# Fetching the second expert rows of a mixture-of-experts kernel at computed tile numbers, with four token tiles mixed on TensorE

## What was changed

For each pair of token tiles the number of stored result tiles that hold all of its high rows is computed from the running count of expert 7's tokens, and the fetch of the pair waits for that number. The high rows of all 16 token tiles go to a buffer of their own, the memory of the weights of expert slot 0, so that no fetch waits for a mix. Token tiles 1, 4, 7 and 10 are mixed by TensorE, as a sum of three products in PSUM (identity times `x1`, and a diagonal of weights times either row), copied by ScalarE and stored from ScalarE's DMA queue; VectorE mixes the other twelve.

```diff
+PAIR = 2
+MIXED_BY_PE = (1, 4, 7, 10)
...
+            high_rows_of = early("first_slot", [P, 3, 2, KC, F])
...
+        low_buf = (wraw[:, :, :, :].rearrange("p s k f -> p (s k) f"), cxq)
+        high_buf = high_rows_of[:, :, :, :, :].rearrange("p m s k f -> p (m s k) f")
+        wdiag = x1T[:, :, :, :].rearrange("p a k c -> p (a k) c")
+        ps_mix = (ps[0], ps[1])
...
# SyncE
-            with sp.Fori(0, NT) as i:
-                sp.wait_ge(row_ready, i + 1)
-                sp.dma_start(out_rows[ds(i * P, P), :],
-                             x1[:, ds(i, 1), 0:D].rearrange("p a d -> p (a d)")).then_inc(out_stored, 16)
+            for n, i in enumerate(mixed_by_dve):
+                sp.wait_ge(row_ready, n + 1)
+                sp.dma_start(out_rows[i * P:(i + 1) * P, :], x1[:, i, 0:D]).then_inc(out_stored, 16)
...
# GpSimd
             for i in range(NT):
-                fetch(i, 0, fetched_low)
-            wait_alone(pool, yt_stored, table_value(pool, T_TILES, NFULL) * 16)
-            for i in range(NT):
-                pool.wait_ge(low_mixed, i + 1)
-                if i >= FLIGHT:
-                    pool.wait_ge(row_ready, i - FLIGHT + 1)
-                fetch(i, 1, fetched_high[i % FLIGHT])
+                fetch(i, 0, low_buf[i // HALF][:, i % HALF, :], fetched_low)
+            pool.wait_ge(high_known, 1)
+            for g in range(NT // PAIR):
+                tiles = table_value(pool, T_HIGH + PAIR * g + PAIR - 1, NFULL // 2)
+                wait_alone(pool, yt_stored, tiles * 16)
+                for i in range(PAIR * g, PAIR * g + PAIR):
+                    fetch(i, 1, high_buf[:, i, :], fetched_high[g])
...
# ScalarE, behind its last tile
+            for n, i in enumerate(MIXED_BY_PE):
+                act.wait_ge(rows_mixed, n + 1)
+                nc.scalar.activation(x1[:, i, 0:D], ps_mix[n % 2][:, :], ACT.Copy).then_inc(row_moved, 1)
+                act.wait_ge(row_moved, n + 1)
+                act.dma_start(out_rows[i * P:(i + 1) * P, :], x1[:, i, 0:D]).then_inc(out_stored, 16)
...
# VectorE
+            def high_rows_known():
+                h = Chain(dve, dve_h, 5, 0)
+                by_tile = lambda ap: ap.unsqueeze(1).broadcast_to([P, NT, NT])
+                of_tile = lambda ap: ap.unsqueeze(2).broadcast_to([P, NT, NT])
+                h.link(V.tensor_tensor(upto_tile, of_tile(io[:, 0:NT]), by_tile(io[:, 0:NT]), ALU.is_ge))
+                dve.wait_ge(last_counted, 1)
+                h.link(V.tensor_tensor(upto_tile, upto_tile, by_tile(ps_last), ALU.mult))
+                h.link(V.tensor_reduce(small[:, 0, :], upto_tile, AX_X, ALU.add))
+                h.link(V.tensor_tensor(upto_tile, of_tile(small[:, 0, :]), by_tile(rowstep[:, 0:NT]), ALU.is_gt))
+                h.link(V.tensor_reduce(small[:, 1, :], upto_tile, AX_X, ALU.add))
+                V.tensor_scalar(tab[:, T_HIGH:T_HIGH + NT], small[:, 1, :], upto[:, E - 2:E - 1], None,
+                                ALU.add).then_inc(high_known, 1)
+                h.close()
+            def weight_diagonals():
+                for n, i in enumerate(MIXED_BY_PE):
+                    for c in range(2):
+                        V.tensor_scalar(wdiag[:, 2 * n + c, :], ident[:, :], wmix[:, c, i:i + 1], None,
+                                        ALU.mult).then_inc(diag_ready, 1)
...
             tile(1)
             mix_weights()
-            with dve.Fori(2, NFULL) as t:
+            tile(2)
+            high_rows_known()
+            tile(3)
+            dve.wait_ge(mix_ready, 1)
+            weight_diagonals()
+            with dve.Fori(4, NFULL) as t:
                 tile(t)
...
-            with dve.Fori(0, FLIGHT) as s:
-                mix(fetch_buf[0], s, s, 0, low_mixed)
-            for i in range(NT):
-                dve.wait_ge(low_mixed, min(FLIGHT + i, NT))
-                dve.wait_ge(fetched_high[i % FLIGHT], 16 * (i // FLIGHT + 1))
-                mix(fetch_buf[i // FLIGHT], i, i % FLIGHT, 1, row_ready)
-                if i + FLIGHT < NT:
-                    mix(fetch_buf[1], i + FLIGHT, i, 0, low_mixed)
+            def mix_high(n, i):
+                dve.wait_ge(low_mixed, n + 1)
+                dve.wait_ge(fetched_high[i // PAIR], 16 * PAIR)
+                mix(high_buf[:, i, :], i, 1, row_ready)
             dve.wait_ge(fetched_low, 16 * NT)
+            mix_low(mixed_by_dve[0])
+            for n, i in enumerate(mixed_by_dve):
+                if n + 1 < len(mixed_by_dve):
+                    mix_low(mixed_by_dve[n + 1])
+                mix_high(n, i)
...
# TensorE, behind the counts of the attention stage
+            nc.tensor.matmul(ps_last, ones[:, :], selb[:, :, E - 1], start=True, stop=True).then_inc(last_counted, 1)
...
# TensorE, behind its last tile
+            pe.wait_ge(diag_ready, 2 * len(MIXED_BY_PE))
+            pe.wait_ge(fetched_low, 16 * NT)
+            for n, i in enumerate(MIXED_BY_PE):
+                to = ps_mix[n % 2][:, :]
+                if n >= 2:
+                    pe.wait_ge(row_moved, n - 1)
+                nc.tensor.matmul(to, ident[:, :], x1[:, i, 0:D], start=True, stop=False)
+                nc.tensor.matmul(to, wdiag[:, 2 * n, :], low_buf[i // HALF][:, i % HALF, :], start=False, stop=False)
+                pe.wait_ge(fetched_high[i // PAIR], 16 * PAIR)
+                nc.tensor.matmul(to, wdiag[:, 2 * n + 1, :], high_buf[:, i, :], start=False, stop=True).then_inc(rows_mixed, 1)
```

More of the change, by code:

```diff
@@ L41 @@
 WARM_UP = 10
-FLIGHT = 8
-T_PAR, T_WREADY, T_ROW, T_PAD, T_FREE, T_LAST, T_LOW, T_TILES, T_END = 0, 48, 96, 144, 152, 160, 162, 163, 164
+PAIR = 2
+MIXED_BY_PE = (1, 4, 7, 10)
+T_PAR, T_WREADY, T_ROW, T_PAD, T_FREE, T_LAST, T_LOW, T_TILES, T_HIGH, T_END = 0, 48, 96, 144, 152, 160, 162, 163, 164, 180
 MAG_SCALE, MAG_FLOOR = 2.0 ** 20, 1.5 * 2.0 ** 14
@@ L92, in early @@
                 return attention_only.enter_context(nc.sbuf_tensor(name, shape, F32))
-            early("first_slot", [P, 3, 2, KC, F])
+            high_rows_of = early("first_slot", [P, 3, 2, KC, F])
             cT = early("cT", [P, 2, KC, S])
@@ L166, in xattn_moe @@
         magx = mags[:, TB * D:2 * TB * D].rearrange("p (t d) -> p t d", d=D)
-        fetch_buf = (wraw[:, :, :, :].rearrange("p s k f -> p (s k) f"), cxq)
+        HALF = 2 * KC
+        low_buf = (wraw[:, :, :, :].rearrange("p s k f -> p (s k) f"), cxq)
+        high_buf = high_rows_of[:, :, :, :, :].rearrange("p m s k f -> p (m s k) f")
+        wdiag = x1T[:, :, :, :].rearrange("p a k c -> p (a k) c")
+        upto_tile = ahead[:, :, :, :].rearrange("p a e f -> p (a e f)").rearrange("p (i j) -> p i j", j=NT)
         spare = cxq[:, 0:TB, :].rearrange("p t d -> p (t d)")
@@ L180, in xattn_moe @@
         ps_cmax, ps_spread, ps_wr, ps_early = ps_at[0], ps_at[1], ps[7], ps[7][:, 2 * TB * E:2 * TB * E + 1]
+        ps_last = ps[7][:, 0:NT]
+        ps_mix = (ps[0], ps[1])
         def part(b, half):
@@ L230, in xattn_moe @@
         counts_done, pads_ready = sem("counts_done"), sem("pads_ready")
+        last_counted, high_known, dve_h = sem("last_counted"), sem("high_known"), sem("dve_h")
+        diag_ready, rows_mixed, row_moved = sem("diag_ready"), sem("rows_mixed"), sem("row_moved")
         table_ready = sem("table_ready")
@@ L238, in xattn_moe @@
         fetched_low = sem("fetched_low")
-        fetched_high = [sem(f"fetched_high{s}") for s in range(FLIGHT)]
+        fetched_high = [sem(f"fetched_high{g}") for g in range(NT // PAIR)]
         low_mixed, row_ready, out_stored = sem("low_mixed"), sem("row_ready"), sem("out_stored")
@@ L246, in xattn_moe @@
         in_choice, in_slots, dve_t, dve_m = sem("in_choice"), sem("in_slots"), sem("dve_t"), sem("dve_m")
+        mixed_by_dve = [i for i in range(NT) if i not in MIXED_BY_PE]
         def wait_alone(eng, sem_, value):
@@ L442, in _, with fetch @@
             expert(E - 1, 1, 10, 11, 0, False)
-            def fetch(i, which, fetched):
+            def fetch(i, which, buf, fetched):
                 nc.gpsimd.indirect_dma_start(
-                    fetch_buf[i // FLIGHT][:, i % FLIGHT, :], None, results[:, :],
+                    buf, None, results[:, :],
                     bass.IndirectOffsetOnAxis(ap=yrow_i[:, i, which:which + 1], axis=0)).then_inc(fetched, 16)
@@ L1101, in _, with mix, mix_low @@
                     tile(t)
[L1104 to L1109, removed]
-            dve.wait_ge(fetched_low, 16 * NT)
-            with dve.Fori(0, FLIGHT) as s:
-                mix(fetch_buf[0], s, s, 0, low_mixed)
-            for i in range(NT):
-                dve.wait_ge(low_mixed, min(FLIGHT + i, NT))
-                dve.wait_ge(fetched_high[i % FLIGHT], 16 * (i // FLIGHT + 1))
-                mix(fetch_buf[i // FLIGHT], i, i % FLIGHT, 1, row_ready)
-                if i + FLIGHT < NT:
-                    mix(fetch_buf[1], i + FLIGHT, i, 0, low_mixed)
+            def mix(buf, i, which, done):
```

(11 more changed lines are left out.)

## The computation

```python
x = x + xattn(layernorm(x), ctx)               # x: 4 x 512 x 512, f32
h = layernorm(x)
probs = softmax(h @ Wr)                         # 2048 tokens, 8 experts
topk_w, topk_idx = top_k(probs, 2)
topk_w = topk_w / sum(topk_w)
for i in range(8):
    w_i = sum(topk_w * (topk_idx == i))
    output += w_i * ((silu(h @ Wg[i]) * (h @ Wu[i])) @ Wd[i])
return x + output
```

## The kernel as it stood

| | us |
|---|---|
| median of 3 runs | 530.77 (527.89 to 531.70) |
| profiled execution | 529.27 |
| its span | 527.7 |
| PE busy | 453.7 (86%) |
| DVE busy | 238.1 (45%) |
| ACT busy | 293.6 (56%) |
| POOL busy | 232.4 (44%) |
| granted TensorE clock in the last three of 40 slices of the span | 0.6, 0.5, 0.5 |

### One profiled run, no edit

One profiled execution on the slowest core, in us unless ns is written; L12 is line 12 of the kernel. 1 busy time (PEld: TensorE's weight loads), 2 busy tenths in 40 slices (PEclk: granted clock), 3 DMA queues, 4 the chain that ended last, 5 costly groups with the idle time before them and its releaser, 6 DMA issues.

```text
span 527.7 us, 8417 instructions
## 1 busy us (share of the span) xinstructions
PE 453.7 (86%) x2164; PEld 348.6 (66%) x2165; DVE 238.1 (45%) x436; ACT 293.6 (56%) x501; POOL 232.4 (44%) x149
## 2 busy tenths in 40 slices
PE   2089998999889999999999999999999999998300
PEld 1044654666667887888888888888888888886200
DVE  7999999987654422221222222122222212222474
ACT  1688998961424746656475665747566574423000
POOL 2000003476731693854835911962840780073272
PEclk9999998997879999999999999999999999999655
DMA  8648201325575263462551641452462131275188
GB/s 308 250 140 299 81 1 41 121 65 213 219 275 201 63 217 139 140 200 63 159 196 60 217 142 40 145 189 85 144 215 60 61 123 57 61 227 190 53 280 324
DMA packets 32368, 79.98 MB, mean 152 GB/s; under 512 B 3808, under 2 KB 3808, under 8 KB 32352
## 3 DMA queue, kind: packets, MB, share of 16 engines
q0 software_dynamic: 11648, 42.08, 23.3%
q1 hardware_dynamic: 20128, 36.64, 20.7%
q10 hardware_dynamic: 576, 1.07, 0.5%
HBM read 51.81 MB, written 27.96 MB: 151 GB/s over the span
## 4 chain that ended last, share of the span: by engine, by line
PE 69%; DVE 16%; POOL 6%; DMA 3%; issue 3%; ACT 2%; POOLq 0%; SPq 0%; ACTq 0%; DVEq 0%
PE ps L1346 35%; PE ps L1359 18%; PE ps L1174 6%; PE ps L1331 3%; POOL wsplit L375 3%; PE ps L1367 2%; PE ps L1201 2%; DVE stats L799 2%; DVE xn L768 1%; DVE xn L770 1%; DMA cxq<-results,yrow_i 1%; POOL wsplit L373 1%; DVE cmaxp L746 1%; DMA x<-in_x_dram 1%; DVE x L818 1%
## 5 line engine op out<-in xcount | busy, mean ns | idle before, releaser
L1346 PE MATMUL ps<-wsplit,rT 128*128 x864 | 211.6, 401 | 3.7 <-DVE rT L1068 3.0
L1346 PEld LDWEIGHTS ps<-wsplit,rT 128*128 128x128 f32 x864 | 160.8, 189 | 40.4 <-issue 4.3
L1359 PE MATMUL ps<-wsplit,hT 128*128 x432 | 110.8, 406 | 3.2 <-issue 3.2
L375 POOL TENSOR_TENSOR wsplit<-wraw,wsplit 128x2048 fp32r<-128x2048 f32 x22 | 101.4, 4608 | 1.8
L1359 PEld LDWEIGHTS ps<-wsplit,hT 128*128 128x128 f32 x432 | 79.6, 191 | 19.9 <-issue 3.4
L1074 DVE TENSOR_TENSOR hid<-ps,sg 128x512 f32<-128x512 f32 x36 | 24.9, 692 | 147.7 <-PE ps L1346 147.7
L373 POOL TENSOR_SCALAR wsplit<-wraw 128x2048 fp32r<-128x2048 f32 x22 | 42.2, 1918 | 109.5 <-PE ps L1359 89.4
L391 POOL DMA_INDIRECT grouped<-x,slot_i x32 | 35.1, 1097 | 86.6 <-DVE x L833 75.8
L672 ACT ACTIVATE yt<-ps 128x512 f32<-128x512 f32 x36 | 21.5, 598 | 86.6 <-PE ps L1359 86.6
L1078 DVE TENSOR_TENSOR hT<-ps,hT 128x512 fp32r<-128x512 f32 x36 | 24.9, 693 | 95.1 <-ACT hT L665 95.1
L1174 PE MATMUL ps<-cT,xT 128*128 128x512 f32 x128 | 63.8, 647 | 0.9 <-ACT xT L523 0.9
(11 more groups left out here) (164 smaller groups left out, 480.9 us busy)
## 6 DMA issues: line engine op xcount, KB each, us to landing
rows<-grouped SPq DMA_DIRECT2D x37, 260.0 KB, 2.7
results<-yt SPq DMA_DIRECT2D x36, 256.0 KB, 2.1
wraw<-in_L_ffn_Wg_dram POOLq DMA_DIRECT2D x8, 1024.0 KB, 5.9
wraw<-in_L_ffn_Wu_dram POOLq DMA_DIRECT2D x8, 1024.0 KB, 5.7
wraw<-in_L_ffn_Wd_dram POOLq DMA_DIRECT2D x8, 1024.0 KB, 5.8
x<-in_x_dram SPq DMA_DIRECT2D x8, 512.0 KB, 8.8
out_dram<-x SPq DMA_DIRECT2D x16, 256.0 KB, 4.3
results<-zero SPq DMA_DIRECT2D x1, 2816.0 KB, 13.3
```

Source lines behind the costliest of these rows:

```text
L375: nc.gpsimd.tensor_tensor(low, wraw[:, stage, :, :], high.bitcast(F32), ALU.subtract).then_inc((w_split, w_first_two, w_ready)[m], 1)
L1346: last = nc.tensor.matmul(bank[:, :], rT[:, xp, k, :], wsplit[:, ds(slot_, 1), m, wp, k, :], start=(n == 0), stop=(n == 3 * KC - 1))
L1359: last = nc.tensor.matmul(ps_y[:, :], hT[:, hp, k, :], wsplit[:, ds(slot_, 1), 2, wp, k, :], start=(n == 0), stop=(n == 3 * KC - 1))
```

## Expected

Old bound: the tail's serial fetch-and-mix chain; new bound: VectorE's mixes, ending near 508, plus 3.05 us for the last store, 511. Gain about 16.5 us, less 1 us for shared DMA engines: 530.8 - 15.6, about 515 us, range 511 to 520.

## Measured

Change in run time: -1.2%.

| | before | after |
|---|---|---|
| median of 4 runs, us | 529.46 (527.89 to 531.70) | 522.76 (519.95 to 526.04) |
| span of the profiled execution, us | 527.7 | 518.3 |

The ratio of the times is 0.988, with a 95% interval of 0.983 to 0.993: faster by 1.2% (the medians are 6.7 us apart), where 515 us and a gain of 15.6 us had been forecast.

What follows compares the result with a forecast made beforehand.

Steps and rivals of the forecast that it cites:

- fit in VectorE's idle time between tiles: Expert stage: six short VectorE table operations and eight diagonals fit between tiles, with no time added to the forecast.
- its scenario of a slower kernel: Nearly all pairs wait for the last tile, stores queue behind fetches, unhidden setup adds 5 us: 536 us; chance of slower 0.01.
- 1 us for shared DMA engines: Tail: 1 us taken back from the gain of about 16.5 us, for stores and late fetches sharing the DMA engines.
- VectorE's 24 mixes: Tail: 24 instead of 32 mixes from 490.02 us, 0.67 to 0.75 us each, 16 to 18 us, ending near 508.
- probably two pairs: Tail: two pairs need expert 7's last tile, so the last four fetches start near 497.5 to 498.5, land by 505 to 506.
- TensorE's mixing: Tail: four tiles as twelve products, two 0.46 us records each, 11 us from 493.7, to 505; copy and store by 509.
- the low clock that the prediction feared: Tail: at a halved clock TensorE's mixing would end at some 515 instead of 509; kernel near 519 us.

## Review

### Why the prediction missed: two terms of its sum

The forecast was 515 us, between 511 and 520, a gain of 15.6 us; the measured median was 522.76 us, a gain of 6.7. Its direction and its mechanism were right: the gain is in the tail, and it comes from second-row fetches that no longer wait for the last result tile. The gate of an expert tile is VectorE's product of its gate and up halves; the tail is counted from the last gate to the end of the span. With every pair made to wait for the last tile, and all else of the change kept, the tail took 45.26 us, as long as before (45.33); with the computed numbers 33.67. Two terms were mis-sized: a setup that was put at nothing cost 5.3 us in the expert stage, and the tail gave 11.7 us instead of 15.6. In the profiled executions 11.66 less 5.33 leaves 6.33 us from the first gate to the end, close to the 6.7 us between the medians.

**The main cause of the shortfall: the setup was not hidden.** The prediction said that the table work (six short VectorE operations that compute the tile numbers) and the eight diagonals "fit in VectorE's idle time between tiles" and put their cost at nothing; only its scenario of a slower kernel had an unhidden setup of 5 us. They were placed directly behind the mixing weights, and the readiness of these weights is also what GpSimd waits for before it splits the weights of expert 1. So the setup met GpSimd's whole-tile operations (1.9 and 4.6 us each) in every execution profiled with it in that place. VectorE operations of 0.41, 0.42 and 0.23 us took 1.78, 2.42 and 3.96 us, each ending at most 0.3 us after an operation of GpSimd. The table took 9.6 us instead of 2.5, longer than VectorE's idle time of about 4.2 us between two operations of successive tiles, so the gate behind it came 14.5 us after the one before it instead of 9.25, and TensorE waited 2.8 us for it. The diagonals were held too (6.50 us instead of 1.66), but cost nothing that the gates show. The setup alone, added to the kernel before, made that 1.2% slower (535.41 us, ratio 1.012). The same setup, issued while GpSimd was idle, cost nothing between the first and the last gate (323.91 us, 323.86 before the change, 329.19 with the change), and the kernel took 519.06 us.

The Trainium skill states such a rule on the page "SBUF — State Buffer", section "Who interferes with whom": VectorE and GpSimd share a pair of ports that one holds for a whole instruction, a VectorE tensor_tensor with both inputs in SBUF contends with GpSimd's reads, a tensor_scalar may, and a tensor_reduce never does on this chip. The trace agrees: both tensor_tensors with two inputs in SBUF and the tensor_scalars were held, while a reduction beside GpSimd's 4.62 us operation took 0.42 us, and VectorE's tile products with one input in PSUM took 0.69 us beside such operations as elsewhere.

The gate after that lost another 1.1 us (10.37 us instead of 9.25). TensorE had idled, and its next 24 products took 7.40 us instead of 5.83; the mean granted clock between 190.2 and 197.8 us was 0.78, part of that stretch thus at the lower of its two levels, 1.2 GHz. About 1 us was given back later: a wait of that size one tile on, in the kernel before, was gone. The net loss between the first and the last gate is 5.33 us in the changed kernel and 5.3 to 6.6 us in all profiled executions with the table in that place.

**The tail gave 11.7 us where 15.6 were forecast** (45.33 to 33.67 us from the last gate on; the forecast was an end at 511 instead of 527.7 us, less 1 us for shared DMA engines). The forecast had VectorE's 24 mixes, one behind the other, as the bound. Instead VectorE stood idle for 6.03 us, until rows landed that had been fetched behind the last result; these late fetches were the bound. Two readings were off:

- Six fetches waited for the last tile, not the four that "probably two pairs" gave: three pairs of token tiles had rows in it. They took from 502.59 to 510.04 us, 7.5 us instead of 5.
- The output's stores and the late fetches share the DMA engines, for which 1 us had been allowed. With an eighth of the output's traffic the tail was 2.9 us shorter in one run, 2.0 us without the 0.9 us by which that run's last down product was shorter, and a fetch landed 2.6 us after its issue instead of 5.2. In the changed kernel the DMA engines were busy all of 500 to 510 us, at 370 GB/s.

The fetch behind the last result also started 5.8 us after the last down product instead of 3.7. With all pairs waiting for the last tile it started 3.7 us after it, as before, and the last result's store took 2.0 us to land, against 3.9 us in the changed kernel: so the work that now starts ahead of that store delays it. Thinning the output took only 0.5 us off; that the rest comes from the second-row fetches in flight is argued, not shown. The last down product itself, behind an idle TensorE, took 5.48 us instead of 4.59 (4.4 to 5.5 over the profiled executions; mean granted clock 0.50 against 0.63).

**Right for other reasons than stated.** TensorE's mixing was forecast to run beside VectorE's, its worth the eight mixes that it saves. It did run in time (0.43 us per record of 512 columns, estimated at 0.46), and the low clock that the prediction feared did not come (granted 1.00 from 500 to 510 us). But without TensorE's share the whole gain was gone: 529.40 us, ratio to the kernel before 0.999. VectorE then still mixed in an unbroken row when the last result was stored, and GpSimd's first late fetch lasted 4.5 and 6.0 us in two traces, until 0.82 us after that row; with TensorE's share it took 1.13 us. The tail was 3.6 and 4.4 us longer in these traces, and the setup's loss in the expert stage (6.6 and 5.3 us) took nearly all that was left of the gain. The forecast counted VectorE's work as time of VectorE alone.

### What to carry to other kernels

Before small operations are put into an engine's idle time, look at what the engine's neighbour does in that very stretch, and at what both wait for: here one semaphore released GpSimd's long operations and VectorE's setup together, and moving the table two tiles later, and the diagonals five, took the cost away. Where a transfer is split so that it can start early, count from the data how much still depends on the last piece, and price the remaining transfers at the load of the stretch into which they move. When the start of a run varies by more than the effect, compare lengths between two events inside the trace.

### What the runs showed of the hardware

- A VectorE operation on 128x16 numbers can last 3.96 us instead of 0.23 beside a GpSimd operation of 4.62 us, and the profile counts it all as busy time: VectorE's share of the setup looks like work.
- It goes the other way too: an indirect fetch of GpSimd, 0.95 us by itself, took 1.0 to 1.4 us where it met one mix of VectorE, and 4.53 and 6.01 us where it met a row of them. Why fetches earlier in the same rows got in after one mix (1.02 us), and these two only after five and seven more, stays open. The Trainium skill, on the page "SBUF — State Buffer" in the section "Who interferes with whom", says that the pair of ports is held for one instruction; by that rule each fetch would wait for one mix of 0.74 us at most, and the two traces show more.
